# Count one-hots laid out group by group, with indices widened on GpSimd before the comparison

### What is the reference?

```python
def _spmm(h, src, dst, inv_deg):
    msg = h[src]
    agg = jax.ops.segment_sum(msg, dst, num_segments=h.shape[0])
    return agg * inv_deg[:, None]

for i in range(1, 7):
    term = _spmm(term, src, dst, inv_deg) / float(i)
    out = out + term
```

### Which lines change?

The one-hots, until now stored with the group of edges innermost (neighbouring elements of one one-hot lie 26 bytes apart, for a half of 13 groups), are stored group by group, so that the 128 elements of one one-hot lie side by side. The comparison then runs over [2 x groups, 8, 16] with 16 contiguous elements innermost. For this GpSimd first writes each index 16 times (`eq_wide`, one copy per half and tile), under a new semaphore `eq_spread`; it writes a half's copies once VectorE has made that half of the tile before (`oh_ready`). The row 0..127 is kept once and no longer repeated per group. The count products read the one-hots in the new layout.

```diff
--- before.py
+++ after.py
@@ -58,6 +58,7 @@
 HALVES = (GPT // 2, GPT - GPT // 2)
 BATCHES = [3] * 7 + [4]
 NB = len(BATCHES)
+DUP = 16
 CHUNKS = (0, 3, 3, 4, 4, 4, 4, 3)
 assert sum(CHUNKS) == T
 SAMPLES = (5, 5, 5, 5, 6)
@@ -178,9 +179,11 @@
 
 
         eq = view(0, 640, F16)[:, 0:2 * G].rearrange("p (a g) -> p a g", a=2)
-        iota_g = view(640, 64 * HALVES[1], F16).rearrange("p (m g) -> p m g", m=128)
+        iota = view(640, 64, F16)
+        eq_wide = [view(704 + h * 2 * HALVES[1] * DUP // 2, HALVES[h] * DUP, F16).rearrange("p (x r) -> p x r", r=DUP)
+                   for h in range(2)]
         OH = 640 + 64 * HALVES[1]
-        oh = [view(OH + h * 128 * HALVES[1], 128 * HALVES[1], F16).rearrange("p (a m g) -> p a m g", a=2, m=128)
+        oh = [view(OH + h * 128 * HALVES[1], 128 * HALVES[h], F16).rearrange("p (x m) -> p x m", m=128)
               for h in range(2)]
         STAGE = OH + 2 * 128 * HALVES[1]
         stage = view(STAGE, R * T * 32, U8).rearrange("p (r m) -> p r m", r=R)
@@ -298,7 +301,7 @@
              "matrix_products", "matrices_ready", "flag_part", "x1_mixed", "flag_sum", "flag_ready",
              "gen_add", "gen_onehot", "gen_batch", "gen_added", "gen_end", "acc_in", "out_done",
              "x1_ready", "dve_last", "y_summed", "y_high", "yt_ready", "route_row", "route_products",
-             "scales_turned", "maxima_ready", "halves_low", "r_ready", "dve_out")
+             "scales_turned", "maxima_ready", "halves_low", "r_ready", "dve_out", "eq_spread")
         S = names
         slot_out = [sem(f"slot_out{j}") for j in range(R)]
         slot_in = [sem(f"slot_in{j}") for j in range(R)]
@@ -486,6 +489,17 @@
                 token_round(i)
 
 
+            def spread(n):
+
+                for h in range(2):
+                    if not isinstance(n, int) or n:
+                        pool.wait_ge(S["oh_ready"], 2 * n + h - 1)
+                    pool.tensor_copy(eq_wide[h].rearrange("p (a g) r -> p a g r", a=2),
+                                     eq[:, :, bass.ds(GPT * n + HALVES[0] * h, HALVES[h])].rearrange("p a (g o) -> p a g o", o=1)
+                                     .to_broadcast([128, 2, HALVES[h], DUP])).then_inc(S["eq_spread"], 1)
+
+            pool.wait_ge(S["local_ready"], GD)
+            spread(0)
             pool.wait_ge(S["scale_kept"], 1)
             pool.wait_ge(S["x1_bias"], 1 + T)
             pool.wait_ge(S["sq_used"], 2 + T)
@@ -499,6 +513,11 @@
                 pool.wait_ge(S["pool_high"], 2 * i + 2)
                 pool.tensor_tensor(u[0][:, t, D:2 * D], pool_t, hi, ALU.subtract).then_inc(S["pool_split"], 1)
 
+            for j in range(1, R):
+                spread(j)
+            with pool.Fori(1, ROUNDS) as i:
+                for j in range(R):
+                    spread(R * i + j)
 
             pool.wait_ge(S["steps_done"], 1)
             bad = pool.value_load(small_i[0:1, 0:1], min_val=0, max_val=1)
@@ -764,7 +783,7 @@
                             ("r_ready", R), ("out_ready", R), ("hid_split", 2)):
                 dve.sem_inc(S[name], c)
             dve.wait_ge(S["cst_in"], 16)
-            link(dve.tensor_copy(iota_g, cst[:, C_IOTA:C_GRP].rearrange("p (m o) -> p m o", o=1).to_broadcast([128, 128, HALVES[1]])))
+            link(dve.tensor_copy(iota, cst[:, C_IOTA:C_GRP]))
 
             dve.wait_ge(S["kvw_in"], 32)
             wv = w_kv[:, :, :].rearrange("p k (g l) -> p (k g) l", l=HD)
@@ -935,11 +954,13 @@
                 for h in range(2):
                     size = HALVES[h]
                     dve.wait_ge(S["batch_done"], NB * n + (NB // 2) * (h + 1))
+                    dve.wait_ge(S["eq_spread"], 2 * n + h + 1)
+                    over = [128, 2 * size, 128 // DUP, DUP]
                     dve.tensor_tensor(
-                        oh[h][:, :, :, 0:size],
-                        iota_g[:, :, 0:size].rearrange("p (o m) g -> p o m g", o=1).to_broadcast([128, 2, 128, size]),
-                        eq[:, :, bass.ds(GPT * n + HALVES[0] * h, size)].rearrange("p a (o g) -> p a o g", o=1)
-                        .to_broadcast([128, 2, 128, size]), ALU.is_equal).then_inc(S["oh_ready"], 1)
+                        oh[h].rearrange("p x (o r) -> p x o r", r=DUP),
+                        iota.rearrange("p (x o r) -> p x o r", x=1, r=DUP).to_broadcast(over),
+                        eq_wide[h].rearrange("p x (o r) -> p x o r", o=1).to_broadcast(over),
+                        ALU.is_equal).then_inc(S["oh_ready"], 1)
 
             dve.wait_ge(S["row_done"], GD + 1)
             one_hots(0)
@@ -1394,7 +1415,7 @@
                 pe.wait_ge(S["batch_out"], NB * n + b + 1)
                 g = sum(BATCHES[:b]) - HALVES[0] * h
                 for s in range(BATCHES[b]):
-                    ins = mm(banks(4 + b % 4)[:, P * s:P * s + P], oh[h][:, 1, :, g + s], oh[h][:, 0, 0:P, g + s],
+                    ins = mm(banks(4 + b % 4)[:, P * s:P * s + P], oh[h][:, HALVES[h] + g + s, :], oh[h][:, g + s, 0:P],
                              start=True, stop=True)
                 ins.then_inc(S["batch_done"], 1)
```

### Where does the old version spend its time?

How to read it: one execution, slowest core, us unless ns; L and a number is a source line. 1 busy time by engine, 2 the same in 40 slices (tenths; PEclk the granted TensorE clock), 3 DMA queues, 4 the chain that set the end, 5 groups by cost and what they waited for, 6 DMA issues and landing times.

```text
span 1456.1 us, 20833 instructions
## 1 busy us (share of the span) xinstructions
PE 1318.2 (91%) x6449; PEld 712.5 (49%) x6449; DVE 661.4 (45%) x1375; ACT 436.1 (30%) x813; POOL 118.7 (8%) x183
## 2 busy tenths in 40 slices
PE   3279867999999989999999999999999999838997
PEld 2135544555555565444444444444444555416775
DVE  2379686555555422222222222222222555557676
ACT  0133364444454421111111111111112222235644
POOL 2032531000000000000000000000000000004221
PEclk9689997999999999999999999999999999959999
DMA  4310021111111110222222222222222111020000
GB/s 131 115 48 1 9 79 33 34 41 36 33 35 42 34 55 31 72 74 76 75 71 74 77 73 72 74 77 74 72 74 74 59 60 61 0 65 19 18 25 28
DMA packets 42107, 80.18 MB, mean 55 GB/s; under 512 B 2350, under 2 KB 21971, under 8 KB 42074
## 3 DMA queue, kind: packets, MB, share of 16 engines
q1 hardware_dynamic: 40596, 78.01, 16.1%
q10 hardware_dynamic: 1078, 1.43, 0.3%
q0 software_dynamic: 400, 0.33, 0.1%
HBM read 59.95 MB, written 19.81 MB: 55 GB/s over the span
## 4 chain that ended last, share of the span: by engine, by line
PE 78%; DVE 7%; issue 5%; ACT 4%; SPq 3%; DMA 2%; POOL 1%; DVEq 0%; ACTq 0%; POOLq 0%
PE ps L1502 46%; PE ps L1397 10%; PE ps L1413 9%; PE ps L1615 4%; ACT big L719 2%; SPq L349 2%; PE ps L1483 2%; DMA region<-in_src 1%; PE ps L1547 1%; PE ps L1597 1%; PE ps L1464 1%; PE ps L1323 1%; PE ps L1284 1%; PE ps L1289 1%; ACT big L724 1%
## 5 line engine op out<-in xcount | busy, mean ns | idle before, releaser
L1502 PE MATMUL ps<-big,region 125*128 125x512 f16 x3125 | 678.4, 379 | 0.0
L1502 PEld LDWEIGHTS ps<-big,region 125*128 125x128 fp8e4 x3125 | 305.6, 98 | 363.5
L960 DVE SCALAR_TENSOR_TENSOR region<-ps,deg,region 125x256 f32<-125x256 f32 x125 | 60.3, 482 | 376.4 <-ACT region L611 376.4
L611 ACT ACTIVATE region<-ps,deg 125x256 f32<-125x256 f32 x150 | 70.9, 473 | 444.5 <-PE ps L1502 441.3
L1397 PE MATMUL ps<-region 128*128 128x125 f16 x625 | 170.7, 405 | 10.4 <-DVE deg L980 10.4
L1413 PE MATMUL ps<-big,region 125*128 125x512 f16 x625 | 167.8, 387 | 0.0
L627 ACT ACTIVATE region<-ps 125x375 fp8e4<-125x375 f32 x200 | 118.7, 594 | 148.5 <-PE ps L1397 147.3
L938 DVE TENSOR_TENSOR region<-region 128x3072 f16<-128x3072 f16 (+1 forms) x50 | 99.8, 1998 | 73.0 <-PE ps L1397 72.3
L1397 PEld LDWEIGHTS ps<-region 128*128 128x128 f16 x625 | 87.5, 140 | 67.2 <-DVE deg L980 10.5
L1413 PEld LDWEIGHTS ps<-big,region 125*128 125x128 fp8e4 x625 | 67.5, 108 | 68.5 <-issue 1.1
L526 POOL COPY acc<-region 125x256 f32 x25 | 10.0, 400 | 1043.1 <-ACT region L688 1043.1
(11 more groups left out here) (241 smaller groups left out, 990.4 us busy)
## 6 DMA issues: line engine op xcount, KB each, us to landing
region<-counts SPq DMA_DIRECT2D x125, 390.6 KB
counts<-region SPq DMA_DIRECT2D x25, 390.6 KB
windows<-region SPq DMA_DIRECT2D x1, 3328.0 KB, 14.3
x<-in_x SPq DMA_DIRECT2D x5, 625.0 KB
term_dram<-acc SPq DMA_DIRECT2D x1, 3125.0 KB
out<-region SPq DMA_DIRECT2D x25, 125.0 KB
big<-in_e_w SPq DMA_DIRECT2D x4, 512.0 KB, 3.7
w_kv<-in_w_kv ACTq DMA_DIRECT2D x1, 512.0 KB, 3.7
```

Of the source, the lines that this page charges most:

```text
L611: act.activation(lo_part[:, j, :], banks(j % 3)[0:P, D:2 * D], ACT.Copy, scale=deg[0:P, bass.ds(at, 1)]).then_inc(S["low_part"], 1)
L960: dve.scalar_tensor_tensor(u_sum[:, j, :], banks(j % 3)[0:P, 0:D], deg[0:P, bass.ds(at, 1)], lo_part[:, j, :], ALU.mult, ALU.add).then_inc ...
L1502: ins = mm(banks(j % 3)[:, :], stage[0:P, j, 128 * c:128 * c + 128].bitcast(F8), u[src][:, c, :], start=(c == 0), stop=(c == T - 1))
```

### What were the times without the change?

| | before |
|---|---|
| time, median of 3 runs | 1454.58 us (1452.22 to 1456.47) |
| the profiled execution's own time | 1458.0 us |
| its span | 1456.1 us |
| PE matmul busy | 1318.2 us (91%) |
| PE weight load busy | 712.5 us (49%) |
| VectorE busy | 661.4 us (45%) |
| ScalarE busy | 436.1 us (30%) |
| GpSimd busy | 118.7 us (8%) |
| chain that ended last | PE 78%; L1502 46%, L1397 10%, L1413 9% |

### What was expected?

The prediction took TensorE to bound the count stage, with VectorE's loop close behind after the change: 75 us from 24 tiles plus 3.5 us for the first, less about 1, make 77 us, from 1454.6 to 1377 us, range 1352 to 1402.

### What happened to the run time?

Run time went down by 6.7%.

| | before | after |
|---|---|---|
| time, median | 1453.65 us (1452.22 to 1456.47, 4 runs) | 1355.95 us (1354.19 to 1357.43, 4 runs) |
| span of the profiled execution | 1456.1 us | 1354.5 us |
| PE matmul busy | 1318.2 us | 1214.8 us |
| VectorE busy | 661.4 us | 653.1 us |
| GpSimd busy | 118.7 us | 148.0 us |

The ratio is 0.9326, with a 95% interval of 0.931 to 0.9342: 97.7 us less. (The two spans differ by a little more, as the profiled execution of the kernel before was one of its long ones.) In the kernel after, L1418 are the count products, L1434 the chunks of the first step, L959 the comparison, L497 GpSimd's copies and L646 the eviction of counts.

The account below looks back on a forecast made before the run.

Parts of the forecast that it names:

- TensorE sets the pace of a tile: Count stage: TensorE is the limit, busy for all 120 us of the stretch; a tile takes 11.13 us before the change.
- The excess of a count product comes from the 26-byte step of both one-hots: Count products on TensorE: 0.229 us each against 0.113 us for 256 contiguous columns, put down to the stride of both operands.
- A count product takes 0.09 us: Count products after the change: between half of 0.113 us and all of it; 25 take 2.25 us, TensorE 7.7 us a tile.
- 8.0 us a tile, as the loop over VectorE loses its slack: Count stage: new term, ScalarE's copy, then next comparison leave no slack, so 8.0 us a tile rather than TensorE's 7.7.
- The comparison keeps its rate: VectorE's comparison: stays at 2.0 us a half, as its innermost run grows from 12 or 13 elements to 16.
- GpSimd's copies take 0.65 us and nothing waits long for them: GpSimd in the count stage: two copies of 384 and 416 elements, about 0.65 us each, on an engine idle there.
- The case that would have made the kernel slower: Count stage: comparison at 4 us a half, GpSimd and VectorE delaying each other, 11.9 us a tile, about 1473 us; slower 0.04.
- 24 tiles and nothing outside the stage: Whole kernel: 24 tiles x (11.13 - 8.0) = 75 us saved in the count stage, nothing changed outside it.
- 3.5 us less about 1: Count stage's start: 25 x 0.14 = 3.5 us saved on the first tile's products, less about 1 us of new waits.

### Why was the prediction right?

The kernel became 97.7 us faster, from 1453.65 to 1355.95 us. The forecast was 1377 us, in a range of 1352 to 1402. The measured time lies inside it, near its lower end, since two terms of the sum were sized too high.

**The main cause.** The moving operand of the 625 count products (125 columns each) was read with a step of 26 bytes from column to column, and that held a product at 0.229 us. Read from contiguous columns it takes 0.057 us, as the count stage, where TensorE is busy almost without a pause, shows. With only this read put back to a step of 24 or 26 bytes the changed kernel took 1453.08 us, 0.9983 of the kernel before (0.997 to 0.9996), so the gain was gone; with only the weights put back it took 1358.16 us, so the gain stayed.

**TensorE sets the pace of a tile: right.** It was busy for all 120 us of the stretch in the middle of the stage before the change, and for 139.03 of 140 us after.

**The excess of a count product comes from the 26-byte step of both one-hots: right in the moving operand, wrong in the weights.** The weight load's record fell from 140 to 99 ns, but with the strided load put back alone a tile took only 0.08 us more, 3 ns a product. So nearly all of the longer load ran beside other work of TensorE and did not hold up the products.

**A count product takes 0.09 us: sized too high.** It was set between half and all of 0.113 us, the pace of a product of 256 columns. Measured is 0.057 us, the lower of these bounds: half of that pace for half of the columns. 25 x (0.09 - 0.057) = 0.8 us a tile, 24 tiles make 20 us. The Trainium skill, TensorE: Matmul & The Clock Gate, section "Wait — 56ns, not 53.3ns?", gives columns / 2.4 GHz and about 2.5 ns more for back-to-back products, an estimate of 54.6 ns for 125 columns; the trace agrees, with 57.

**8.0 us a tile, as the loop over VectorE loses its slack: wrong, the term was too high.** A tile took 7.02 us, where 25 chunks of the step (5.41) and 25 products (1.43) make 6.84. That leaves 0.2 us for all else, not 0.3 on top of 7.7. The loop over VectorE kept its slack: busy for 115.81 of 140 us, VectorE stayed 17% below the limit. How near the edge was shows when it is slowed: without GpSimd's copies the comparison of a half took 3.35 or 3.62 us and a tile 9.06 us.

**The comparison keeps its rate: right.** A half took 1.83 us in the mean, against 2.00 before. The kernel that had the short comparison but both strided reads took 1456.73 us, the time of before, so this shortening is no part of the gain. The rate hangs on how the second operand is laid out. With each index read again and again in place, instead of from 16 copies side by side, the 3072 elements took 3.35 us for 1.75. The Trainium skill, VectorE: DVE Perf Modes, section "What auto-detection actually checks", says that the engine takes two elements a cycle if every operand is 16-bit with a step of one. By that rule the repeated element halves the rate, and the trace agrees.

**GpSimd's copies take 0.65 us and nothing waits long for them: right, though the size was a little too high.** They took 0.51 and 0.53 us in the steady stage. From 250 to 380 us VectorE waited for them 3 times, 2.2 us in all. The case that would have made the kernel slower, a comparison at half rate and engines that hold each other up, did not come. In the steady stage a copy falls into the gap in which VectorE waits for TensorE, or beside its work for the new term, and neither grows. The two engines can hold each other up: two copies of 384 elements that began just after a comparison had begun took 2.25 and 2.11 us in place of 0.51, but this happens in the first tiles alone, where nobody waited for them.

**24 tiles and nothing outside the stage: right.** 24 x (11.14 - 7.02) = 98.9 us, and what follows the start of the last tile's chunks has the same length, 953.0 and 952.9 us. For the first tile, whose products run alone, and the start the forecast was 3.5 us less about 1, so 2.5 us. The stage was 101.0 us shorter, which leaves 2.1 us for them. The first 31 products, up to the first chunk, took 4.68 us in place of 7.12, 2.4 us less. The sum came out, but its 3.5 us took the saving of full clock for granted: the granted clock was 0.50 there, and a contiguous product took 0.122 us (18 in 2.20 us) and not 0.057.

### What carries over to other kernels?

For a product with few columns, compare the start-to-start pace with that of a product from contiguous operands before taking TensorE's busy time for work: here 0.229 us stood for 125 columns that need 0.057. Lay the moving operand out so that its columns are contiguous first, since a strided weight load hid almost wholly here, at 3 ns a product. The engine that writes the new layout must keep its own rate, and an idle engine that makes a few copies of the small operand can see to that: without it half of the gain was lost.

### What did the runs show of the hardware?

- The price of a strided moving read (f16, 125 columns) by step, with contiguous weights: contiguous 0.057 us, 8 bytes 0.107 us, 16 bytes 0.22 us, 24 or 26 bytes (11.02 us a tile) the same as 16 within 0.04 us a tile. So it grows and then stays. The two strided prices fit 1.7 to 1.8 ns for each 16 bytes touched. By that estimate a step of 4 bytes, with four columns in 16 bytes, would cost 125 / 4 x 1.76 = 55 ns and so be free; that wasn't tried.
- The price of the strided read did not follow TensorE's clock. The first 31 count products ran at a granted clock of 0.50, the 1.2 GHz level, in both kernels. The timeline of the kernel before:

```profile
226.27 7.30 PE L1397 MATMUL ps<-region 128*128 128x125 f16 x31 [10.39 <-DVE deg L980]
```

  And of the kernel after:

```profile
225.84 4.17 PE L1418 MATMUL ps<-region 128*128 128x125 f16 x31 [10.59 <-DVE deg L1001]
```

  In the kernel before, the first chunk starts at 233.39, so the strided ones took 7.12 / 31 = 0.23 us each, as at full clock. The contiguous ones took 0.122 us at this clock (the first 18 in 2.20 us), about twice their 0.057. With a step of 8 bytes 12 products took 1.54 us, 0.128 each: at the lower clock this step costs next to nothing.
- The Trainium skill, SBUF — State Buffer, section "Door 1: The DMA port swizzle (why `[64,N]` ≈ `[32,N]`)", tells of 16-byte lines, of which a second access hides the latency. At 16 bytes the trace bears out a price for each new line. At 8 bytes, with two accesses to a line, it differs at full clock: the product took 0.107 us where 0.057 is the full rate, and the measurement decides. Only at a granted clock of 0.50 did two accesses nearly suffice (0.128 us for 0.122).
- A strided weight load of 128 columns (24 or 26 bytes) has a record of 143 ns against 99, and of these 44 ns only 3 ns a product reach the pace. With the moving operand strided too it is as little: 11.11 us a tile for 11.02.
- GpSimd's copy and VectorE's comparison did not run well side by side. The timeline of both engines in the first tiles of the kernel after:

```profile
227.38 3.71 DVE L959 TENSOR_TENSOR region<-region 128x3072 f16<-128x3072 f16 x2 [1.60 <-PE ps L1418]
...
229.20 2.25 POOL L497 COPY region<-region 128x384 f16<-128x384 f16 x1 [4.74 <-DVE region L959]
```

  The copy began as the second comparison had just begun, took 2.25 us and ended at 231.45, 0.36 us after that comparison (231.09). A copy at 239.04 did the same: 2.11 us, with its end 0.37 us after that of the comparison. Where the same copy found no comparison running it took 0.51 us, in the first tiles too (at 230.39 in the kernel with only the moving operand's read put back). The two comparisons took 3.71 us, against 1.75 + 1.89 = 3.64 in the steady stage, so that GpSimd bears the cost.
- VectorE's comparison of f16 elements ran at 1.09 ns an element (3.35 us / 3072) with one operand an index read again and again, and at 0.57 ns (1.75 us / 3072) with 16 copies of it side by side.
